# A graph network's node stage and relation table between two edge passes, as one pipeline over seven parts

**Profiler page.** One profiled execution on the slowest core, in us unless ns is written; L12 is line 12 of the kernel. 1 busy time (PEld: TensorE's weight loads), 2 busy tenths in 40 slices (PEclk: granted clock), 3 DMA queues, 4 the chain that ended last, 5 costly groups with the idle time before them and its releaser, 6 DMA issues. The chain is left out here.

```text
span 18179.3 us, 308276 instructions
## 1 busy us (share of the span) xinstructions
PE 7968.8 (44%) x37359; PEld 7212.8 (40%) x37360; DVE 9528.7 (52%) x29380; ACT 5143.7 (28%) x21700; POOL 12047.1 (66%) x12648
## 2 busy tenths in 40 slices
PE   5445433345566666654333333334233333333333
PEld 4444433335555555552333333333233333333332
DVE  4333333336777777776777763334344444444444
ACT  2222222224444444433211110000233333333332
POOL 5777777766777777764777777774455555555551
PEclk6555555555555555556555555555555555555555
DMA  3111111114333333334111111112112222222221
GB/s 79 43 43 44 36 27 27 27 32 107 86 87 87 86 88 89 88 93 146 26 26 26 30 44 27 27 27 34 33 42 42 43 42 42 42 43 42 42 42 27
DMA packets 714912, 936.82 MB, mean 52 GB/s; under 512 B 296631, under 2 KB 326921, under 8 KB 711331
## 3 DMA queue, kind: packets, MB, share of 16 engines
q0 software_dynamic: 405680, 430.78, 14.3%
q1 hardware_dynamic: 307831, 494.19, 8.8%
HBM read 711.99 MB, written 205.77 MB: 50 GB/s over the span
## 5 line engine op out<-in xcount | busy, mean ns | idle before, releaser
L242 POOL DMA_INDIRECT ring_rows<-t_d,ring_tiles x6256 | 5971.2, 954 | 2060.3 <-issue 1721.7
L242 POOL DMA_INDIRECT ring_rows<-x_d,ring_tiles x3128 | 2972.1, 950 | 2235.4 <-ACT ring_tiles L279 1338.0
L242 POOL DMA_INDIRECT ring_rows<-in_x,ring_tiles x3128 | 2969.5, 949 | 1069.9 <-issue 886.0
L1045 PE MATMUL l_ps<-ring_rows,l_oh 128*128 x6464 | 1482.9, 424 | 2542.1 <-DMA ring_rows<-t_d,ring_tiles 1298.3
L1045 PEld LDWEIGHTS l_ps<-ring_rows,l_oh 128*128 128x128 f32 x6464 | 1409.0, 330 | 2616.7 <-issue 2616.7
L825 PE MATMUL l_ps<-l_msg,l_oh 128*128 128x65 f32 x6464 | 1480.7, 421 | 2125.8 <-DVE acc L617 1045.1
L825 PEld LDWEIGHTS l_ps<-l_msg,l_oh 128*128 128x128 f32 x6464 | 1409.2, 330 | 2205.8 <-DVE acc L617 1857.3
L617 DVE TENSOR_TENSOR acc<-acc,l_ps 128x65 f32 x3232 | 723.8, 224 | 2419.0 <-DVE acc L617 1776.9
L1572 PE MATMUL gat_ps<-gat_msg,gat_oh 128*128 128x72 f32 x6464 | 1488.4, 425 | 1107.6 <-DVE gat_msg L1632 1107.6
L2097 PE MATMUL p_pr<-srb,p_ohT 128*128 x3232 | 436.7, 185 | 3379.4 <-DVE p_sc L2146 3231.3
L1572 PEld LDWEIGHTS gat_ps<-gat_msg,gat_oh 128*128 128x128 f32 x6464 | 1409.0, 330 | 1224.1 <-DVE gat_tot L1652 1155.9
(11 more groups left out here) (350 smaller groups left out, 11614.9 us busy)
## 6 DMA issues: line engine op xcount, KB each, us to landing
cur_d<-gat_cur SPq DMA_DIRECT2D x404, 288.0 KB
gat_keyrow<-keyb_d SPq DMA_DIRECT2D x404, 256.0 KB
p_keyrow<-keyb_d SPq DMA_DIRECT2D x404, 256.0 KB, 3.3
ring_rows<-t_d,ring_tiles POOLq DMA_INDIRECT x6256, 2.4
t_d<-mi_tab SPq DMA_DIRECT2D x49, 1024.0 KB, 4.3
ring_rows<-in_x,ring_tiles POOLq DMA_INDIRECT x3128
ring_rows<-x_d,ring_tiles POOLq DMA_INDIRECT x3128, 2.5
l_ea<-in_edge_attr SPq DMA_DIRECT2D x50, 500.0 KB
```

The costliest lines, as they stand in the source:

```text
L242: pool.indirect_dma_start(self.rows[:, q * U + s, :], None, table, bass.IndirectOffsetOnAxis(self.idx[:, q, s:s + 1], 0), engine_sem=signa ...
L1045: ins = pe.matmul(ps[:, r % 2, s, 0:D], oh[:, r % 2, s, :], row, start=True, stop=True)
```

**Starting point.**

| | before |
|---|---|
| time, median of 3 runs | 18181.9 us (18178.63 to 18216.43) |
| profiled execution, its own time | 18181.14 us |
| profiled execution, span | 18179.3 us |
| PE busy | 7968.8 us (44%) |
| DVE busy | 9528.7 us (52%) |
| ACT busy | 5143.7 us (28%) |
| POOL busy | 12047.1 us (66%) |

**Task.**

```python
x = _layernorm(x + _L0_gnn_ref(x, edge_weight1, src, dst, L0_gnn_W, L0_gnn_b), axis=-1)
x = _layernorm(x + _L1_gnn_ref(x, edge_attr_16, dst, src, ...), axis=-1)
x = _layernorm(x + _L2_gnn_ref(x, L2_gnn_weight, src, dst, edge_type_16), axis=-1)
x = _layernorm(x + _L3_gnn_ref(x, edge_index, L3_gnn_W, L3_gnn_a), axis=-1)

def _layernorm(x, axis=-1, eps=1e-05):
    m = jnp.mean(x, axis=axis, keepdims=True)
    v = jnp.var(x, axis=axis, keepdims=True)
    return (x - m) / jnp.sqrt(v + eps)

# inside _L3_gnn_ref: 12,500 nodes, 64 features, 400,000 edges, 2 heads
    def head(Wh, ah):
        h = inputs * Wh
        score = (h @ ah[:D])[row] + (h @ ah[D:])[col]
        e = jnp.exp(jnp.where(score > 0, score, ALPHA * score))
        rowsum = jax.ops.segment_sum(e, row, num_segments=n)
        h_prime = jax.ops.segment_sum(e[:, None] * inputs[col], row, num_segments=n)
        return h_prime / rowsum[:, None]
```

**Change tried.**

`nodes_2` and `table_3` become one block, `late_nodes`, unrolled over seven parts of 14 node blocks. VectorE keeps the add, the means and the scaling; ScalarE takes the squares, the square root, the copy of the transposes, the copy of the features into the table, and the copies of the products. TensorE transposes two blocks at a time (128 x 128, straight from `m.x`) and multiplies by a block-diagonal 128 x 8 `v`, so a part has seven transposes and seven products. ScalarE hands over a part after it has done the square and the root of the next one. The table is stored part by part from two buffers. The weights are loaded twice, once for each half of the partitions, in six transfers. The bf16 parts `srb3` now lie in the array `srb` of the second layer. The calls of the fourth layer are otherwise unchanged.

```diff
-def nodes_2(nc, m):
...
-def table_3(nc, m, W, a):
...
+SUMW = HEADS3 * D + HEADS3
+RW = D + HEADS3
+
+def late_nodes(nc, m, W, a):
+
+    BK, V = 14, 2 * HEADS3
+    BLOCKS, BKP = WINS // BK, BK // 2
+    assert BLOCKS * BK == WINS
+    PER, HANDS = 8, (4, 6)
+    with ExitStack() as ctx:
+        def sb(n, shape, dt=F32):
+            return ctx.enter_context(nc.sbuf_tensor(f"ln_{n}", shape, dt))
+
+        wT, aT, v = sb("wT", [2 * D, HEADS3]), sb("aT", [2 * D, 2, HEADS3]), sb("v", [2 * D, 2, V])
+        yT, tab, ssr = sb("yT", [P, BKP, P]), sb("tab", [P, 2, BK, RW]), sb("ssr", [P, WINS, HEADS3])
+        sq = sb("sq", [P, BK, D])
+        mean, var, rstd = [sb(n, [P, BK]) for n in ("mean", "var", "rstd")]
+        pt = ctx.enter_context(nc.psum_tensor("ln_pt", [P, 8, P], F32))
+        po = ctx.enter_context(nc.psum_tensor("ln_po", [P, 512], F32))
+        s_w, s_v, s_node, s_hand, s_turned, s_yT, s_mm, s_tab, s_split = [m.sem(f"ln_{n}") for n in (
+            "w_in", "v", "node_chain", "act", "turned", "copied", "product", "table_made", "split")]
+        s_out = [m.sem(f"ln_out{r}") for r in range(2)]
+        block = ctx.enter_context(nc.Block())
+
+        def windows(b):
+            return slice(b * BK, (b + 1) * BK)
+
+        @block.sync
+        def _(sp):
+            with nc.allow_non_contiguous_dma(reason="768 weights, once"):
+                for h in range(2):
+                    half = slice(h * D, (h + 1) * D)
+                    sp.dma_start(wT[half], W.rearrange("h d -> d h")).then_inc(s_w, 16)
+                    for t in range(2):
+
+                        sp.dma_start(aT[half, t], a[:, (1 - t) * D:(2 - t) * D].rearrange("h d -> d h")).then_inc(s_w, 16)
+            x3 = m.x3_d.rearrange("(j p) w -> p j w", p=P)
+            for b in range(BLOCKS):
+                sp.wait_ge(s_tab, b + 1)
+                sp.dma_start(x3[:, windows(b), :], tab[:, b % 2]).then_inc(s_out[b % 2], 16)
+            for r in range(2):
+                sp.wait_ge(s_out[r], 16 * len(range(r, BLOCKS, 2)))
+
+        @block.tensor
+        def _(pe):
+            pe.wait_ge(s_v, 3)
+            for b in range(BLOCKS):
+                pe.wait_ge(s_node, (b + 1) * PER)
+                if b >= 1:
+                    pe.wait_ge(s_yT, b)
+                for i in range(BKP):
+                    j = b * BK + 2 * i
+                    ins = pe.transpose(pt[:, i, :], m.x[:, j:j + 2, :].rearrange("p j d -> p (j d)"), m.ident[:])
+                ins.then_inc(s_turned, 1)
+                pe.wait_ge(s_yT, b + 1)
+                if b >= 1:
+                    pe.wait_ge(s_tab, b)
+                for i in range(BKP):
+                    ins = pe.matmul(po[:, i * 2 * V:(i + 1) * 2 * V], yT[:, i, :], v[:].rearrange("d t h -> d (t h)"), start=True, stop=True)
+                ins.then_inc(s_mm, 1)
+
+        @block.scalar
+        def _(act):
+            def hand_over(b):
+                act.wait_ge(s_turned, b + 1)
+                if b >= 1:
+                    act.wait_ge(s_mm, b)
+                act.copy(yT[:], pt[:, 0:BKP, :]).then_inc(s_yT, 1)
+                if b >= 2:
+                    act.wait_ge(s_out[b % 2], 16 * (b // 2))
+                act.copy(tab[:, b % 2, :, 0:D], m.x[:, windows(b), :])
+                act.wait_ge(s_mm, b + 1)
+                made = po[:, 0:BK * V].rearrange("p (j w) -> p j w", w=V)
+                act.copy(tab[:, b % 2, :, D:RW], made[:, :, 0:HEADS3])
+                act.copy(ssr[:, windows(b), :], made[:, :, HEADS3:V]).then_inc(s_tab, 1)
+
+            for b in range(BLOCKS):
+                act.wait_ge(s_node, b * PER + HANDS[0])
+                act.activation(sq[:], m.x[:, windows(b), :], ACT.Square).then_inc(s_hand, 1)
+                act.wait_ge(s_node, b * PER + HANDS[1])
+                act.activation(rstd[:], var[:], ACT.Sqrt).then_inc(s_hand, 1)
+                if b >= 1:
+                    hand_over(b - 1)
+            hand_over(BLOCKS - 1)
+
+        @block.vector
+        def _(dve):
+            dve.memset(v[:], 0.0).then_inc(s_v, 1)
+            link = Link(dve, s_node)
+            for b in range(BLOCKS):
+                x = m.x[:, windows(b), :]
+                link.turn(0, b, PER)
+                link(dve.tensor_tensor(x, x, m.acc[:, windows(b), 0:D], ALU.add))
+                link(dve.reduce_sum(mean[:], x, AX.X))
+                link(dve.tensor_scalar(mean[:], mean[:], 1.0 / D, None, ALU.mult))
+                link(dve.tensor_tensor(x, x, bc(mean[:], 2, D), ALU.subtract))
+                assert link.n == HANDS[0]
+                if b == 0:
+                    dve.wait_ge(s_w, 96)
+                    dve.wait_ge(s_v, 1)
+                    for h in range(2):
+                        half = slice(h * D, (h + 1) * D)
+                        dve.tensor_tensor(v[half, h].rearrange("d (t h) -> d t h", t=2), aT[half], bc(wT[half], 1, 2), ALU.mult).then_inc(s_v, 1)
+                dve.wait_ge(s_hand, 2 * b + 1)
+                link(dve.reduce_sum(var[:], sq[:], AX.X))
+                link(dve.tensor_scalar(var[:], var[:], 1.0 / D, LN_EPS, ALU.mult, ALU.add))
+                assert link.n == HANDS[1]
+                dve.wait_ge(s_hand, 2 * b + 2)
+                link(dve.reciprocal(rstd[:], rstd[:]))
+                link(dve.tensor_tensor(x, x, bc(rstd[:], 2, D), ALU.mult))
+                assert link.n == PER
+            dve.wait_ge(s_tab, BLOCKS)
+            link = Link(dve, s_split)
+            split(dve, link, ssr[:], m.srb3, HEADS3)
+
...
             middle(nc, m, s1, bb1, W2)
             with nc.sbuf_tensor("acc2", [P, WINS, ACCW], F32) as m.acc, ExitStack() as held:
                 second_pass(nc, m, m.t2_d.rearrange("j p (r o) -> (j p r) o", o=D), Ring(nc, m, "ring2", D, 16, held), m.rel_d, src, dst)
-                nodes_2(nc, m)
-            with nc.sbuf_tensor("srb3", [P, WINS, 3 * HEADS3], BF16) as m.srb3:
-                table_3(nc, m, W3, a3)
-                with nc.sbuf_tensor("tab3_u", [P, 1, TROWS], U32) as m.tab_u, nc.sbuf_tensor("tab3_f", [P, 1, STEPS], F32) as m.tab_f, ExitStack() as held:
-                    ring = Ring(nc, m, "ring3", RW, 20, held)
-                    step_plan(nc, m, m.by_src_d[0:EDGES], (m.to_dst_d[0:EDGES],), ring, m.x3_d, False)
-                    m.acc = held.enter_context(nc.sbuf_tensor("acc3", [P, WINS, SUMW], F32))
-                    pass_3(nc, m, ring)
-                    nodes_3(nc, m)
+                m.srb3 = m.srb[:].rearrange("p j w -> p (j w)")[:, 0:WINS * 3 * HEADS3].rearrange("p (j w) -> p j w", w=3 * HEADS3)
+                late_nodes(nc, m, W3, a3)
+            with nc.sbuf_tensor("tab3_u", [P, 1, TROWS], U32) as m.tab_u, nc.sbuf_tensor("tab3_f", [P, 1, STEPS], F32) as m.tab_f, ExitStack() as held:
+                ring = Ring(nc, m, "ring3", RW, 20, held)
+                step_plan(nc, m, m.by_src_d[0:EDGES], (m.to_dst_d[0:EDGES],), ring, m.x3_d, False)
+                m.acc = held.enter_context(nc.sbuf_tensor("acc3", [P, WINS, SUMW], F32))
+                pass_3(nc, m, ring)
+                nodes_3(nc, m)
             put_nodes(nc, m, out)
```

More of the change, by code:

```diff
@@ L1895, in _ @@
                     turn(q + 2)
-def nodes_2(nc, m):
+SUMW = HEADS3 * D + HEADS3
[5 more added lines that the diff above has]
+    PER, HANDS = 8, (4, 6)
     with ExitStack() as ctx:
         def sb(n, shape, dt=F32):
-            return ctx.enter_context(nc.sbuf_tensor(f"n2_{n}", shape, dt))
-        sq, norm = sb("sq", [P, WINS, D]), Norm(sb)
-        s_dve, s_root = m.sem("n2_chain"), m.sem("n2_root")
-        block = ctx.enter_context(nc.Block())
[L1908 to L1919, removed]
@@ L1922 @@
-SUMW = HEADS3 * D + HEADS3
-RW = D + HEADS3
-def table_3(nc, m, W, a):
[L1928 to L1940, removed]
+            return ctx.enter_context(nc.sbuf_tensor(f"ln_{n}", shape, dt))
@@ L1949, in _ @@
-            sp.wait_ge(s_tab, BLKS + 1)
-            sp.dma_start(m.x3_d.rearrange("(j p) w -> p j w", p=P), xs[:, :, 0:RW]).then_inc(s_out, 16)
-            sp.wait_ge(s_out, 16)
+            with nc.allow_non_contiguous_dma(reason="768 weights, once"):
[4 more added lines that the diff above has]
+                        sp.dma_start(aT[half, t], a[:, (1 - t) * D:(2 - t) * D].rearrange("h d -> d h")).then_inc(s_w, 16)
@@ L1953, in _ @@
+            x3 = m.x3_d.rearrange("(j p) w -> p j w", p=P)
[4 more added lines that the diff above has]
+                sp.wait_ge(s_out[r], 16 * len(range(r, BLOCKS, 2)))
         @block.tensor
         def _(pe):
[L1955 to L1960, removed]
-                ins.then_inc(s_turned, 1)
-                pe.wait_ge(s_xT, g + 1)
-                for j in range(BLK):
-                    ins = pe.matmul(po[:, j * V:(j + 1) * V], xT[:, j, :], v[:].rearrange("d t h -> d (t h)"), start=True, stop=True)
+            pe.wait_ge(s_v, 3)
@@ L1968, in _ @@
         def _(act):
-            with act.Fori(0, BLKS) as g:
-                act.wait_ge(s_turned, g + 1)
```

(10 more changed lines are left out.)

**Effect.** Run time went down by 0.7%.

| | before | after |
|---|---|---|
| time, median of 3 runs | 18181.9 us (18178.63 to 18216.43) | 18062.95 us (18059.91 to 18070.59) |
| ratio, all runs of the two | 1 | 0.993 (95% interval 0.9907 to 0.9952) |
| profiled execution, span | 18179.3 us | 18061.2 us |

The account below looks back on a forecast made before the run. Nothing overlapped in the 182.2 us stretch; afterwards VectorE's chain sets the pace. Seven parts (52 us), late weights (3), last hand-over (9) and store (7) make 71, 111 less; minus a few us for unrolling: 18,075 us, range 18,055 to 18,100.

Parts of the forecast that it names:

- a few microseconds for unrolled code: In the changed stretch: a few us taken off the forecast saving of 111 us because the code is now unrolled.
- The pace of a part: In each of the seven parts: VectorE's chain sets the pace, at 7.4 us a part.
- the five large operations: VectorE's operations on a seventh of the array: about 0.99 us each, 5.0 us a part.
- the small operations and the two trips to ScalarE: In each part: small operations 0.9 us, the square on ScalarE with its handover 1.1, the root 0.4.
- The hand-over fits: In each part: ScalarE's copy, products and two small copies, about 4.6 us, just fit beside VectorE's 4.5 until the next square.
- The wait for six weight loads: At the first part: the six weight loads come about 3 us too late.
- The last part's transposes, copies and products: At the end of the stretch, behind the seven parts: they add 9 us.
- its store: The last part's store: a seventh of 33.3 us plus a fixed cost, 7 us.
- The way to the other side: Fourth pass, some 5,300 us: moved `srb3` or shifted buffers cost 3%, 160 us, giving about 18,230; chance of slower 0.01.

**Why the prediction was right in its mechanism and 12 us too high.**

**The main cause.** The stretch between the third pass and the plan of the fourth fell from 182.23 to 70.21 us, since three costs that stood one behind the other were cut or covered. A ladder of kernels splits the 112.0 us. Two blocks in each transpose and product alone, put into the kernel before, took the stretch to 137.37, 44.9 less. The new pipeline without the overlap of node stage and hand-overs has 98.75, another 38.6 less; of these the store by parts is 28.1, by a run of the pipeline with a single store, and the other 10.5 are the net of several small changes, which were not separated by runs. By the traces of these two kernels the node stage with the weights takes 5.1 us longer in parts (53.6 for 48.6, to the first hand-over), and the way from there to the last store 16.0 less (38.8 for 54.9), as a turn is down from about 7.45 to 5.74 us and the copy of all features (3.43 us) no longer stands behind the last turn. The overlap gives the last 28.5. The split depends on the order: taken out of the pipeline, the pairs cost 23.1 us and not 44.9, since VectorE's chain covers part of what they save.

**The step that failed: a few microseconds for unrolled code.** The prediction took the stretch to 71 us, 111 less than the 182.2 that it takes before, and then gave back some 4 us, by its sum, for code that is now unrolled, to come to 18,075. No row stood behind this term, and nothing of it was there: VectorE starts the second part 0.04 us behind the first (its last operation of the first part starts at 12463.78 and takes 1.09 us, the next starts at 12464.91), and none of the waits inside a part is for anything but the square, the root and, in the first, the weights. The 4 us are a third of the 12 by which the measured 18062.95 us lay below the forecast. Another 6 lie outside the stretch and are no larger than the scatter there: its start, in six traces, varies by 8.6 us, and what follows it up to the last node stage by 8.5. One more is the stretch itself (112.0 less, not 111), and one the difference between the medians (119 us) and the two traces (118.1). The range of 18,055 to 18,100 holds the median of the three runs, but the ratio of all runs, 0.993 (0.9907 to 0.9952), times the median before is 18,054.6 us, just below it. That it lies 0.4 us below the bound and not above it is chance, as it hangs on one of the three runs before, 18216.43 us, where the other two took 18178.63 and 18181.9. The lower bound left 20 us under a forecast that had itself been raised without a row, while the three runs before lay 38 us apart; it was too near.

**The pace of a part: the right engine, the size a little short.** VectorE was forecast to set the pace with 7.4 us a part; it sets it, with 7.68. The term that was short is the five large operations, forecast at 0.99 us each and measured at 1.09: 0.5 us a part, of which the small operations and the two trips to ScalarE gave back 0.2. Seven large operations take 7.63 us where one over the whole array took 6.69: each operation carries some 0.16 us that does not shrink with its size (7 x 1.09 less 6.69, over 6). The Trainium skill, "VectorE: DVE Perf Modes", in its section on the TRN2 errata, gives (N + 151) / 0.96 ns for an fp32 `tensor_tensor` add on N elements. The trace agrees: the add took 1.09 us at 896 elements (1.091 by it) and 6.69 at 6272 (6.691 by it).

**The hand-over fits.** ScalarE's hand-over was forecast at 4.6 us and said to just fit beside 4.5 us of VectorE, though by these figures it was 0.1 too long. It took 4.4 and ends 0.78 us before the next square can start, as VectorE takes 5.1 us from the root to there. So the fit came with both sizes a little wrong, each on the safe side. The fit needs the pairs: with one block in each transpose and product a hand-over came every 10.99 us, and TensorE and ScalarE set the pace: the stretch grew to 93.29 us.

**The ends.** The wait for six weight loads was forecast to put the first part back by 3 us; the first part took 9.36 us, 1.7 more than the others. The last part's transposes, copies and products were forecast at 9 us and took 8.6; its store, forecast at 7, took 6.2. Seven parts at 7.68 are 1.8 us more than forecast, and these ends 2.5 less: the errors nearly cancel, so that 71 us forecast stands so close to 70.21 measured is in part luck.

**The way to the other side.** The forecast's rival was a fourth pass 3% longer, 160 us, by the new place of `srb3`. It did not come: the plan and the pass took 5453.90 us against 5458.54, and two traces with the place of before have 5450.49 and 5458.54.

**What to carry to other kernels.**

Where stages stand in series between two passes, sum the stretch from its own rows, and nothing else: 112 us came out of 182 here, although the stretch is 1% of the span and no engine's share of the whole shows it. The chain of small operations was paid by their number here, so twice the work in each (two 64-wide blocks in one 128-wide transpose and product) took its turns from 99 us to 51 before any overlap. Overlap then needs the covered chain to be shorter than the covering one: 4.4 us beside 5.1 fitted, and 10.99 us a hand-over with single blocks did not. A part of a large operation should be priced with its fixed time, 0.16 us here, and a safety margin that no row supports is better left out of the centre and put into the range.

**What the runs showed of the hardware.**

TensorE ran at half of its full clock in the stretch, before and after (granted clock 0.50, 1.2 GHz). With single blocks in the pipeline, where TensorE was busy for 9.26 of 11 us in each of the two parts ahead, the granted clock rose to 2.4 GHz for a short time and fell back: from 12524 to 12526 it is 1.00, and from 12527 on 0.50 again. It was up before the products of that part began at 12524.70. The windows of that kernel, with the columns as above:

```profile
core 0: us, PE busy (x) PEld busy (x) DVE busy (x) ACT busy (x) POOL busy (x), PEclk, DMA share, GB/s
12512.00:12523.00 11.00, 9.26 (x42) 8.30 (x42) 6.04 (x8) 3.82 (x7) 0.00 (x0) 0.50 0.24 43
12523.00:12526.00 3.00, 1.30 (x12) 1.31 (x12) 2.92 (x3) 2.49 (x2) 0.00 (x0) 0.91 0.22 21
12524.00:12526.00 2.00, 1.30 (x12) 1.31 (x12) 1.93 (x3) 1.49 (x2) 0.00 (x0) 1.00 0.00 0
12526.00:12528.00 2.00, 2.00 (x15) 2.00 (x15) 1.61 (x3) 0.00 (x0) 0.00 (x0) 0.74 0.00 0
12528.00:12532.00 4.00, 3.92 (x18) 2.97 (x18) 1.53 (x4) 1.37 (x5) 0.00 (x0) 0.50 0.46 105
```

The 28 products of that part took 4.10 us instead of 6.13, and the part 8.96 instead of 10.99: the clock gave back 2 us of the stretch. What made it rise in this part and not in others, with the same work, is not shown.
